# Second attention's programs written out for 59 sequences, with setup work moved at both of its borders

**Profile.** How to read it: one execution, slowest core, us unless ns; L and a number is a source line. 1 busy time by engine, 2 the same in 40 slices (tenths; PEclk the granted TensorE clock), 3 DMA queues, 4 the chain that set the end, 5 groups by cost and what they waited for, 6 DMA issues and landing times. The chain is left out here.

```text
span 1929.1 us, 75204 instructions
## 1 busy us (share of the span) xinstructions
PE 1759.5 (91%) x24428; PEld 1579.5 (82%) x24429; DVE 1418.3 (74%) x3947; ACT 1437.1 (74%) x4036; POOL 1025.4 (53%) x1891
## 2 busy tenths in 40 slices
PE   2999999999999999699999999999379999999992
PEld 2899999999999999478888888877268999999992
DVE  5788888888888887588888888898565555555551
ACT  2777777777777777388888888888567777777781
POOL 4444444444444442137777777777624455555552
PEclk7999999999999999799999999999689999999996
DMA  4111111111111110501121111111244434443345
GB/s 115 30 25 27 29 24 24 24 27 29 25 24 24 27 29 7 124 7 53 56 72 64 37 35 39 35 37 38 74 118 62 63 58 58 61 61 59 59 61 148
DMA packets 89821, 94.99 MB, mean 49 GB/s; under 512 B 21133, under 2 KB 80763, under 8 KB 89599
## 3 DMA queue, kind: packets, MB, share of 16 engines
q0 software_dynamic: 35808, 45.77, 13.1%
q1 hardware_dynamic: 53823, 44.29, 8.6%
q10 hardware_dynamic: 64, 3.15, 0.5%
HBM read 58.18 MB, written 41.28 MB: 52 GB/s over the span
## 5 line engine op out<-in xcount | busy, mean ns | idle before, releaser
L1873 POOL DMA_INDIRECT total<-y_out,dest x142 | 228.4, 1608 | 242.3 <-DVE y_out L1973 176.0
L1948 DVE TENSOR_TENSOR h_lo<-hf,h_hi 128x256 f16<-128x256 f32 x426 | 174.0, 423 | 157.8 <-ACT h_hi L1904 155.3
L1994 PE MATMUL banks<-c_xt,h_all 128*128 128x256 f16 x2130 | 281.7, 275 | 3.3 <-ACT hf L1910 1.9
L1910 ACT ACTIVATE hf<-banks,b 128x256 f32<-128x256 f32 x426 | 202.2, 475 | 101.5 <-PE banks L1994 43.6
L404 ACT ACTIVATE prob<-banks,low 128x128 f32<-128x128 f32 x768 | 220.3, 382 | 36.0 <-DVE low L539 36.0
L1994 PEld LDWEIGHTS banks<-c_xt,h_all 128*128 x2130 | 205.0, 99 | 23.9 <-issue 4.2
L1994 PE MATMUL banks<-w_hi,h_hi 128*128 x852 | 210.9, 248 | 2.3 <-issue 0.9
L1994 PE MATMUL banks<-w_lo,h_hi 128*128 x852 | 210.4, 247 | 0.0
L1994 PE MATMUL banks<-w_hi,h_lo 128*128 x852 | 210.4, 247 | 0.0
L1131 ACT ACTIVATE u_prob<-banks,u_low 128x128 f32<-128x128 f32 x768 | 205.8, 416 | 0.3 <-DVE u_low L1276 0.3
L625 PE MATMUL banks<-xt_hi,w_qk_a_hi 128*128 128x128 f16 x768 | 169.4, 221 | 4.1 <-DVE xt_c L527 4.1
(11 more groups left out here) (324 smaller groups left out, 6651.2 us busy)
## 6 DMA issues: line engine op xcount, KB each, us to landing
u_stage<-x_queue SPq DMA_DIRECT2D x71, 197.0 KB
total<-h_all SPq DMA_DIRECT2D x64, 96.0 KB
raw_w<-in_L_ffn_w SPq DMA_DIRECT2D x8, 576.0 KB, 12.4
raw_w<-in_L_ffn_w SPq DMA_DIRECT2D x11, 384.0 KB, 10.6
raw_w<-in_L_ffn_w SPq DMA_DIRECT2D x22, 192.0 KB, 11.0
total<-y_out,dest POOLq DMA_INDIRECT x142, 3.5
x_queue<-u_rows,u_slot_now POOLq DMA_INDIRECT x128, 2.7
x_queue<-padding SPq DMA_DIRECT2D x8, 197.0 KB, 4.2
```

Of the source, the lines that this page charges most:

```text
L1873: nc.gpsimd.indirect_dma_start(out=route.total, out_offset=bass.IndirectOffsetOnAxis(ap=dest[u][:, a:a + 1].bitcast(U32), axis=0), in_=y_o ...
L1910: nc.scalar.activation(hf[c][:], bank_h[(HC * u + c) % DEPTH][:, 0:TILE], ACT.Gelu, bias=mix.b1[:, bass.ds(expert[u] * HC + c, 1)], scale= ...
L1948: nc.vector.tensor_tensor(h_lo[c][:], hf[c][:], h_hi[c][:], ALU.subtract).then_inc(h_lo_ready, 1)
L1994: return nc.tensor.matmul(dst, lhsT, rhs, start=start, stop=stop, **k)
```

**Starting point.**

| what | value |
|---|---|
| median of 3 runs | 1928.78 us |
| profiled execution: its own time, its span | 1930.94 us, 1929.1 us |
| busy PE, DVE, ACT, POOL | 91%, 74%, 74%, 53% |
| mean granted TensorE clock | 0.966 |
| second attention, from the barrier before it to the one behind it | about 786 to 1407 us of the span |

**Task.**

```python
def _L0_ffn_ref(x, ln1_g, ln1_b, qkv_w, qkv_b, proj_w, proj_b, ln2_g, ln2_b, gate_w, w1, b1, w2, b2):
    x = x + _attention(_layer_norm(x, ln1_g, ln1_b), qkv_w, qkv_b, proj_w, proj_b)
    xn = _layer_norm(x, ln2_g, ln2_b).reshape(B * N, C)
    moe_out = _moe_mlp(xn, gate_w, w1, b1, w2, b2).reshape(B, N, C)   # top 2 of 8, gelu(xn w1 + b1) w2 + b2
    return x + moe_out

h = embeddings(...)
h = h + _L0_attn_ref(_layernorm(h, axis=-1), ...)
h = h + _L0_ffn_ref(_layernorm(h, axis=-1), ...)
```

**Patch.**

`AHEAD + 2` in the call of `pipeline` becomes `n_seq - 13` on VectorE, ScalarE and GpSimd, so that all but four turns of each are written out. Lower halves, bias rows and the output bias become steps of turns 1 and 2; the bias rows are made in 33 partitions by one instruction in place of one per row. At the end half of the padding is issued by ScalarE's queue, row loads wait for the first two paddings only, two upper halves, one lower half and the loads of experts 5 and 6 move into the expert stage, and the Gelu warm-up moves ahead of the barrier.

```diff
--- before
+++ after
@@ -765,8 +765,7 @@
         sp.dma_start(self.wp[:, 0, :], A["L0_ffn_proj_w"][0:P, :]).then_inc(done, 16)
         sp.dma_start(self.wp[0:DB, 1, :], A["L0_ffn_proj_w"][P:D, :]).then_inc(done, 16)
         load_split(sp, done, self.g, A["L0_ffn_gate_w"], N_EXP)
-        for r in (64, 96):
-            sp.dma_start(self.qk_b[r:r + 1, :], A["qk_dup_b"]).then_inc(done, 16)
+        sp.dma_start(self.qk_b[64:97, :], A["qk_dup_b"].partition_broadcast(33)).then_inc(done, 16)
         sp.dma_start(self.p_b[64:65, :], A["L0_ffn_proj_b"]).then_inc(done, 16)
         with nc.allow_non_contiguous_dma(reason="columns of 192 numbers, once"):
             v_b = A["L0_ffn_qkv_b"][0, 2 * D:3 * D]
...
@@ -962,18 +963,14 @@
             with sp.Fori(0, n_seq) as t:
                 sp.wait_ge(h_ready, t + 1)
                 sp.dma_start(route.total[bass.ds(P * t, P), :], h_all[:, seq(t)]).then_inc(mix.total_set, 16)
-            table.pad_queues(sp, route, mix)
+            table.pad_queues(sp, route, mix, range(N_EXP // 2))
             for u in range(4):
                 sp.wait_ge(queued[u], 8 * n_seq)
-            sp.wait_ge(table.padded[0], 16)
-            sp.wait_ge(table.padded[1], 16 * (N_EXP - 1))
+            sp.wait_ge(table.padded[0], 16 * table.FIRST_PADS)
             sp.wait_ge(table.table_ready, 3)
-            sp.wait_ge(weights_ready, 1)
+            sp.wait_ge(split_step, SPLIT)
             for j in range(2):
                 table.load_rows(sp, route, j, j)
-            for e in range(mix.EARLY):
-                sp.wait_ge(mix.lo_ready, 3 * e + 3)
-                mix.load(sp, A, mix.STAGES + e)
         @block.gpsimd
         def _(pool):
@@ -1056,7 +1053,7 @@
             nc.gpsimd.affine_select(out=before[:], in_=all_ones[:], compare_op=ALU.is_gt, fill=0.0, base=0,
                                     pattern=[[1, P]], channel_multiplier=-1).then_inc(consts_ready, 1)
             pool.wait_ge(given.loaded, given.LOADS)
-            pool.wait_ge(tokens_ready, 2)
+            pool.wait_ge(tokens_ready, 1)
             pool.wait_ge(consts_ready, CONSTS)
             def turn(run):
@@ -1073,7 +1070,7 @@
                 run(gap_of, 5)
                 run(enqueue, 7)
-            pipeline(pool, n_seq, turn, AHEAD + 2, 4)
+            pipeline(pool, n_seq, turn, n_seq - 13, 4)
             for u in range(4):
                 pool.wait_ge(queued[u], 8 * n_seq)
...
@@ -1178,10 +1175,12 @@
                 run(exps, 1, 0, 0)
                 run(exps, 1, 1, 0)
-            pipeline(act, n_seq, turn, AHEAD + 2, 4)
+            pipeline(act, n_seq, turn, n_seq - 13, 4)
             act.wait_ge(mix.total_set, 16 * (n_seq + TILE // P))
-            for e in range(mix.STAGES):
+            for e in range(mix.EARLY_HIGH):
                 mix.split_high(nc, act, e)
+            table.pad_queues(act, route, mix, range(N_EXP // 2, N_EXP))
+            nc.scalar.activation(mix.warm[:], half_pow[:], ACT.Gelu)
         @block.vector
         def _(dve):
@@ -1200,55 +1199,58 @@
                 nc.vector.tensor_scalar(gain1[:, i:i + 1], given.norm1[:, 2 * i:2 * i + 1], W_SCALE * (1.0 + LN_EPS) ** -0.5, None, ALU.mult).then_inc(gain_ready, 1)
                 nc.vector.tensor_scalar(gain2[:, i:i + 1], given.norm2[:, 2 * i:2 * i + 1], W_SCALE, None, ALU.mult).then_inc(gain_ready, 1)
             dve.wait_ge(gain_ready, 4)
-
-
...
-            for r in (64, 96):
+            nc.vector.tensor_scalar(tokens[:], given.token_rows[:], 0.5, -float(TILE), ALU.mult, ALU.add).then_inc(tokens_ready, 1)
+            dve.wait_ge(zeroed, ZEROED)
+            nc.vector.memset(stats1[0][:], 0.0).then_inc(begun, 1)
+            dve.wait_ge(begun, 1)
+
+            def lower_halves(s, u):
+                if not isinstance(s, int) or s > 0:
+                    return
+                n_hi = 0
+                for w, st, gain in ((w_qk, given.qk, gain1), (w_v, given.v, gain1), (w_g, given.g, gain2)):
+                    for i, (lo, hi, n) in enumerate(((w.a_lo, w.a_hi, P), (w.b_lo, w.b_hi, P if w is w_g else DB))):
+                        n_hi += 1
+                        dve.wait_ge(hi_ready, n_hi)
+                        nc.vector.scalar_tensor_tensor(lo[0:n, :], st[0:n, i, :], gain[0:n, i:i + 1], hi[0:n, :],
+                                                       ALU.mult, ALU.subtract).then_inc(split_step, 1)
+
+            def bias_rows(s, u):
+                if not isinstance(s, int) or s > 0:
+                    return
+                dve.wait_ge(bv_made, 1)
+                nc.vector.tensor_tensor(bv[:, 0:1], bank_e[:, 0:1], given.bv[:, 0:1], ALU.add).then_inc(bv_ready, 1)
+                nc.vector.tensor_tensor(bv[0:DB, 1:2], bank_e[0:DB, 1:2], given.bv[0:DB, 1:2], ALU.add).then_inc(bv_ready, 1)
+                dve.wait_ge(bias_made, 1)
                 for i in range(2):
                     c = slice(i * HALF, (i + 1) * HALF)
-                    nc.vector.tensor_tensor(given.qk_b[r:r + 1, c], bank_w[i][r:r + 1, 0:HALF], given.qk_b[r:r + 1, c], ALU.add
+                    nc.vector.tensor_tensor(given.qk_b[64:97, c], bank_st[0][64:97, i, 0:HALF], given.qk_b[64:97, c], ALU.add
                                             ).then_inc(split_step, 1)
-            for r in (0, 32):
-                nc.vector.tensor_scalar(bg[r:r + 1, :], bank_o[r:r + 1, 0:N_EXP], W_SCALE, None, ALU.mult).then_inc(split_step, 1)
...
-
+                nc.vector.tensor_scalar(bg[:], bank_o[0:33, 0:N_EXP], W_SCALE, None, ALU.mult).then_inc(split_step, 1)
+                dve.wait_ge(split_step, 9)
+                nc.vector.tensor_scalar(bqk_hi[64:97, :], given.qk_b[64:97, :], W_SCALE, None, ALU.mult).then_inc(split_step, 1)
+                nc.vector.tensor_copy(bg_hi[:], bg[:]).then_inc(split_step, 1)
+                dve.wait_ge(split_step, 11)
+                nc.vector.tensor_copy(w_qk.b_lo[64:65, :], bqk_hi[64:65, :]).then_inc(split_step, 1)
+                nc.vector.scalar_tensor_tensor(w_qk.b_lo[96:97, :], given.qk_b[96:97, :], W_SCALE, bqk_hi[96:97, :], ALU.mult,
+                                               ALU.subtract).then_inc(split_step, 1)
+                nc.vector.tensor_copy(bias_g[0:1, :], bg_hi[0:1, :]).then_inc(split_step, 1)
+                nc.vector.tensor_tensor(bias_g[32:33, :], bg[32:33, :], bg_hi[32:33, :], ALU.subtract).then_inc(split_step, 1)
+
+            def out_bias_row(s, u):
+                if not isinstance(s, int) or s > 0:
+                    return
+                dve.wait_ge(out_bias_made, 1)
+                nc.vector.tensor_tensor(w_p[64:65, 1, :], bank_o[64:65, 0:D], given.p_b[64:65, :], ALU.add).then_inc(out_row_ready, 1)
+                dve.wait_ge(mix.consts_loaded, mix.CONSTS)
+                nc.vector.tensor_scalar(mix.padding[:, :, D], mix.rest[:], 0.5, float(route.tokens), ALU.mult, ALU.add).then_inc(tokens_ready, 1)
...
@@ -1354,6 +1356,7 @@
             def turn(run):
                 run(first_stats, 0)
                 run(first_moments, 0)
+                run(lower_halves, 1)
                 run(both, 8)
                 run(second_stats, 5)
                 run(second_moments, 5)
@@ -1367,6 +1370,8 @@
                 run(pt_low, 3, 1)
                 run(pt_low, 3, 0)
                 run(z_low, 1)
+                run(bias_rows, 1)
+                run(out_bias_row, 2)
                 run(z2_low, 5)
                 run(v_low, 2)
                 run(slots, 7)
@@ -1374,7 +1379,7 @@
                 run(minima, 2, 0)
                 run(make_x1, 4)
-            pipeline(dve, n_seq, turn, AHEAD + 2, 4)
+            pipeline(dve, n_seq, turn, n_seq - 13, 4)
             dve.wait_ge(running_ready, n_seq)
             dve.wait_ge(mix.folded, N_EXP * HC)
             nc.vector.tensor_tensor(mix.b1[:], bank_e[:, 2 * P:2 * P + N_EXP * HC], mix.b1_raw[:], ALU.add)
@@ -1394,21 +1399,22 @@
                 mm(bank_e[0:m, c:c + 1], given.v[:, 0, d], ln1_b[:, 1:2], True, False)
                 last = mm(bank_e[0:m, c:c + 1], given.v[0:DB, 1, d], ln1_b[0:DB, 3:4], False, True)
             last.then_inc(bv_made, 1)
-            for r in (64, 96):
-                for i in range(2):
...
-            pe.wait_ge(weights_ready, 1)
+            for i in range(2):
+                c = slice(i * HALF, (i + 1) * HALF)
+                mm(bank_st[0][64:97, i, 0:HALF], ln1_b[:, 1:2].to_broadcast([P, 33]), given.qk[:, 0, c], True, False)
+                mm(bank_st[0][64:97, i, 0:HALF], ln1_b[0:DB, 3:4].to_broadcast([DB, 33]), given.qk[0:DB, 1, c], False, True)
+            mm(bank_o[0:33, 0:N_EXP], ln2_b[:, 1:2].to_broadcast([P, 33]), given.g[:, 0, :], True, False)
+            mm(bank_o[0:33, 0:N_EXP], ln2_b[0:DB, 3:4].to_broadcast([DB, 33]), given.g[0:DB, 1, :], False, True).then_inc(bias_made, 1)
+            pe.wait_ge(zeroed, ZEROED)
             pe.wait_ge(consts_ready, CONSTS)
+
+            def out_bias(s, u):
+                if not isinstance(s, int) or s > 0:
```

(83 more changed lines are left out.)

**Outcome.** The edit saved 0.99% of the run time.

| | before | after |
|---|---|---|
| median (lowest to highest) | 1929.99 us (1927.04 to 1931.93, 4 runs) | 1911.01 us (1907.89 to 1912.45, 4 runs) |
| ratio of after to before | | 0.9901, 95% interval 0.9881 to 0.992 |
| profiled execution: time, span | 1930.94, 1929.1 us | 1907.89, 1906.1 us |
| mean granted TensorE clock in it | 0.966 | 0.976 |

The kernel became 19.0 us faster. The two profiled executions are 23 us apart: the one of after is the fastest of its four, at a granted clock of 0.976 where the other three had 0.969 to 0.972. So the traces tell where the time went, and the medians how much of it there is.

A forecast was written before the change was run, and what follows sets the result against it. TensorE was taken to bound the second attention's steady part, with the borders carrying the change: 10 + 1 + 8 = 19 us off 1928.8 gives 1910 us, range 1899 to 1920.

The forecast's parts named there:

- The first border: Before the second attention's first projection: new order starts it at about 798.5 us instead of 808.6, a gain of 10 us.
- The loops: Steady part of the second attention: writing out the three other programs saves little on TensorE's path; 1 us allowed.
- The second border: Between second attention and expert stage: start 12 us earlier, 4 us charged back, so 8 us remain.
- the step that named the holder: Barrier before the expert stage: SyncE issues expert loads until 1406.3 us; the first expert's lower half, ended at 1394.4, is then last.
- The forecast of the barrier: Barrier before the expert stage: with the same 1.3 us of barrier, the stage starts at 1395.8 us, 12 us earlier.
- What is given back: Start of expert stage: upper halves of experts 3 and 4 (about 2.8 us) and a possible ScalarE wait; 4 us charged.
- a possible wait of ScalarE for a later load: Expert stage: ScalarE may wait for expert 5's later load; included in the 4 us charge.
- Slower by starved instruction streams: Second attention, 59 sequences: three engines' straight code starved, 0.35 us per sequence, 21 us, ending at 1931; slower given 0.03.

**Why the prediction was right in its sum, and where a step of it missed.**

The sum was 10 us at the first border, 1 in the steady part and 8 at the second, 1910 us in all; the median is 1911.0, 19.0 us below the kernel before. The main cause of the gain is that two stretches of setup work around the second attention, for which TensorE has to wait, became shorter: from the first memset to the first projection 22.2 us became 12.8 in the traces, and from the tile table, the last thing that the routing makes, to the first work behind the barrier 16.6 us became 5.5. The kernel with the old first border takes 10.8 us more than the changed one, that with the old second border 7.6 us more, that with the old loops 1.0 us less, which is no difference. The changed kernel was measured in another call than these; counted by the ratios to the kernel before the three are 8.7 more, 6.0 more and 1.9 less, with intervals of 3 to 4 us each.

- **The first border: right, in size and chain.** The prediction walked the new order (upper halves, lower halves, the first z, bias rows of 4 us, the output bias product of 1.5 us) and put the first projection at 798.5 us; it started at 798.2, against 808.6 before. The bias rows took 4.0 us. Of the 10.8 us that undoing it costs, 3.4 came back when only the merged rows (33 partitions in one instruction) were undone; the rest goes with the order. The split is rough: in the traces it is 5.1 of 12.5 us, and 3.1 of the 5.1 are a wait for sums that TensorE made at a fallen clock. The Trainium skill, "VectorE: DVE Perf Modes", section "Why `tensor_reduce` can't reduce along partition axis", calls each partition lane an independent pipeline that streams along the free dimension; the traces agree: two additions of 33x384 took 1.04 us, four of 1x384 took 2.10, 0.52 to 0.53 us for each of either.
- **The loops: right, and small.** One microsecond was allowed because TensorE's only steady wait, 0.3 us per sequence for a ScalarE copy, is made of ScalarE's own work. It stayed (15.0 us in 460 before, 16.2 after), and each jump back costs 0.07 to 0.12 us per four sequences, 0.8 to 1.4 us in all. With the loops back the kernel took 1909.99 us. The Trainium skill, "Runtime: NRT & Kernel Launch", section "Instruction fetch mechanics", warns that a taken branch out of the fetch window stalls the engine and holds that against loops; here a body of four sequences cost 0.1 us in 34.5 at each jump back. Whether that 0.1 us is such a stall no trace shows.
- **The second border: 8 us is what it gave, but the step that named the holder missed.** The prediction said that SyncE held the barrier with expert loads until 1406.3 us, and that without them VectorE would be last. The expert loads were only the end of the chain. With only those and one lower half back the kernel took 1914.40 us, 3.4 more; with only the eight paddings back in front of the row loads it took 1919.08, 8.1 more, as much as with the whole border undone. Eight paddings (rows that fill up the ends of the experts' queues) take SyncE 8.4 us to issue and must land before the rows may be read, so the row loads went out 8.2 us behind the tile table (1399.3 against 1391.1); with four on each of two queues, and a wait for the first two only, it is 2.2 us. The paddings were not in the prediction at all. The forecast of the barrier was still near, 4.7 us behind the tile table against 5.5 measured, and that is luck: it assumed that nothing of SyncE's was left, and the change happens to clear the paddings as well. Even so the last thing in front of the barrier was SyncE's row loads, 0.4 us behind VectorE's lower half.
- **What is given back: 2.4 us, not 4, and only partly by the work that was charged.** Charged at 4 us were two upper halves in front of the first input cast and the first Gelu, and a possible wait of ScalarE for a later load, which did not come. The 2.8 us that the prediction counted are what one upper half takes (1384.8 to 1387.6); two are 5.6. Most of it lay where ScalarE would have waited anyway. The first cost about 0.5 us: TensorE's transposed rows were there at 1387.0 and the cast began at 1387.5. The second cost about 1.0: the first product began at 1388.5, before its Gelu followed 1.4 us behind it, now 2.5. The rest is rows that are late: 1.4 us for the first tile, and 3.7 us for the third, whose load waits for gates that VectorE makes behind the lower halves of two experts (with one of them and the loads put back this wait was gone); these overlap with ScalarE's delay. The lead of 11.0 us at the barrier, counted from the tile table, is 9.7 at the first input cast and 8.6 at the output of tile 0. Forecast were 12 at the barrier and 4 given back; the two errors partly cancel, which is why 8 came out near.
- **Slower by starved instruction streams: did not happen.** Straight code for 59 sequences showed periods of 8.60 us, with a few of up to 8.87.

The Trainium skill, "DMA: Bandwidth & Descriptors", section "Issuing engines are not separate DMA queues", says that issuing on several engines saves only the sequencer's time, which is usually small next to the transfer. For one padding the trace agrees: 1.05 us on the queue against 4.2 us from issue to landing, in the kernel before. In a series of eight the queue's time is the larger part, 8.4 us on one queue; on two it is 4.8, while the landing of one then takes 5.4 to 5.7.

What stays open is the 23 us between the two profiled executions against 19 in the medians. In the trace it appears as 1.0 us ahead of the second attention and 2.4 us in the expert stage. Of the latter 2.0 are one wait for a row tile, 2.2 us in the kernel before and 0.2 in the changed one; as none of the six kernels with a part put back shows that step either (5.8 us between the outputs of tiles 2 and 3 in all of them and the changed one, 7.8 in the one before), it cannot be put down to the change or to the execution. Why one execution gets half clock in a stretch where another gets full clock was not tried.

**What to carry to other kernels.**

Between two stages ask of each engine's queue what it holds in front of the barrier, and follow the chain back past its last member: here the expert loads ended it, but the eight serial paddings before the row loads made more of it, and removing the end alone would have left most of the gap. Work that only the second sequence needs, or one row of it, belongs behind the first one's start; small rows that need the same operation go into one instruction over more partitions. Here unrolling a loop whose body is already 34 us long saved about 1 us in 500 in the trace, and nothing that the medians showed.

**What the runs showed of the hardware that was not expected.**

- The granted clock falls at the first border at different points in executions of the same work: sixteen float32 passes with one weight column took 5.95 us with the clock at 1.00 (2.4 GHz) and 9.11 us at a mean of 0.66, after the same barrier and with 1.7 us of idle TensorE ahead of both. Border costs read from one trace are uncertain by 3 us for that reason alone.
- A padding, whose address is first loaded into a register, costs its queue 1.05 us where SyncE issues eight alone (8.39 us), and 1.2 us on each queue where SyncE and ScalarE issue four at once (4.76 and 4.85 us). The issuing instruction itself takes 0.37 us on SyncE; the rest passes between two of them. So two queues took 57% of the time of one and not half.
- A weight of 33 equal columns costs TensorE hardly more than one of a single column. At a granted clock of 1.00 eight float32 passes of 384 columns took 3.11 us (0.39 each, in the kernel with the paddings put back), sixteen with one column 5.95 us (0.37 each, in the kernel before).
